# Weaving the first 100 dense row groups of a graph network kernel into its two sorts

## What was changed

A generator `woven` walks the sorting network and puts a "rows" event (one dense group's tick) behind each turn and, between turns, whenever the nominal time since the last tick reaches 5.0 and over 5.0 is left before the next turn. A "copies" event follows behind the next turn or step. By its rules the first sort takes about 62 groups and the second about 29; the rest run in a loop behind the second sort. On each engine a tick works on neighbouring groups (m+1, m, m-1, m-2). The loads start before the sorts. The transposition of `dest_x` moves behind the second sort and its bank 5 result to bank 0, since the banks 2 to 7 now belong to the dense groups.

```diff
+        def took(kind, two):
+            return {"step": 2.6 if two else 1.0, "flip": 0.4, "turn": 0.0}[kind]
+
+        def woven(single_below, first, until, space):
+            events = list(network(single_below))
+            m, since, late = first, 0.0, None
+            for at, (kind, arg, two) in enumerate(events):
+                yield kind, arg, two
+                since += took(kind, two)
+                room = 0.0
+                for k, _, t in events[at + 1:]:
+                    if k == "turn":
+                        break
+                    room += took(k, t)
+                if late is not None and kind != "flip":
+                    yield "copies", late, False
+                    late = None
+                if late is None and m < until and (kind == "turn" or since >= space and room > 5.0):
+                    yield "rows", m, False
+                    late, since, m = m, 0.0, m + 1
+            if late is not None:
+                yield "copies", late, False
...
+        SPACE_1, SPACE_2 = 5.0, 5.0
...
 # TensorE
+            def dense_tick(m):
+                dense_mul(m)
+                if m + 1 < NA:
+                    dense_turn(m + 1, False)
+
+            dense_turn(0, True)
+            pe.wait_ge(w_ready, 1)
...
+            for kind, arg, two in woven(0, 0, NA, SPACE_1):
+                if kind == "rows":
+                    dense_tick(arg)
+                if kind in ("rows", "copies"):
+                    continue
...
+            for m in range(NA_2, NA):
+                dense_tick(m)
...
-            pe.wait_ge(w_ready, 1)
-            dense(0, NA)
 # ScalarE
+            def dense_tick(kind, m):
+                if kind == "rows":
+                    if m >= 2:
+                        dense_apply(m - 2)
+                else:
+                    if m + 1 < NA:
+                        dense_copy(m + 1)
+                    if m >= 1:
+                        dense_root(m - 1)
...
+                if kind in ("rows", "copies"):
+                    dense_tick(kind, arg)
+                    continue
...
-            dense(0, NA)
 # VectorE
+            def dense_tick(m):
+                if m >= 2:
+                    dense_scale(m - 2)
+                if m >= 1:
+                    dense_z(m - 1)
+                if m + 1 < NA:
+                    dense_x(m + 1)
+                if m >= 1:
+                    dense_var(m - 1)
+
+            dense_x(0)
...
+                if kind == "rows":
+                    dense_tick(arg)
...
-            dense(0, NA)
```

More of the change, by code:

```diff
@@ L161, in gnn_kernel @@
         dy = sb("dy", [P, 2, 4, D])
-        dstat_x = sb("dstat_x", [P, 2, 4, 3])
+        dstat_x = sb("dstat_x", [P, DX, 4, 3])
         dstat_z = sb("dstat_z", [P, 2, 4, 3])
@@ L299, in did_v @@
         def did_v(kind, two):
-            return {"step": 5 if two else 2, "flip": 1, "turn": 0}[kind]
+            return {"step": 5 if two else 2, "flip": 1, "turn": 0}.get(kind, 0)
+        def took(kind, two):
[19 more added lines that the diff above has]
+                yield "copies", late, False
         moves = sum(kind != "flip" for kind, _, _ in network())
@@ L306, in gnn_kernel @@
         PACK_V = 9
+        SPACE_1, SPACE_2 = 5.0, 5.0
+        NA_1 = sum(kind == "rows" for kind, _, _ in woven(0, 0, NA, SPACE_1))
+        NA_2 = NA_1 + sum(kind == "rows" for kind, _, _ in woven(LOGN, NA_1, NA, SPACE_2))
         SORT_V = PACK_V + sum(did_v(kind, two) for kind, _, two in network())
@@ L343, in _, with dense_rows_for @@
             sp.dma_start(bias_bc[:, :], b0.partition_broadcast(P)).then_inc(weights_in, 16)
+            def dense_rows_for(m):
+                if m + DX < NA:
+                    load_dense(sp, m + DX)
+                if m >= 2:
+                    store_dense(sp, m - 2)
+            for m in range(DX):
+                load_dense(sp, m)
             sp.wait_ge(guard_set, 1)
@@ L347, in _ @@
             sp.dma_start(keys_dram[P + NSORT:].rearrange("(a f) -> a f", a=1), kbefore[0:1, 0:P]).then_inc(keys_out, 16)
+            for m in range(NA_1):
+                dense_rows_for(m)
             sp.wait_ge(keys_done, 1)
@@ L360, in _ @@
             sp.dma_start(seg_dram.rearrange("(p f) -> p f", f=FREE), seg8[:, :]).then_inc(seg_out, 16)
[L362 to L367, removed]
+            for m in range(NA_1, NA):
+                dense_rows_for(m)
+            store_dense(sp, NA - 2)
+            store_dense(sp, NA - 1)
             def segments(gb, i):
@@ L578, in _ @@
             pe.wait_ge(signs_copied, 2)
[L579 to L620, removed]
             def dense_turn(m, first):
@@ L644, in dense_mul @@
                     mm.then_inc(dmul, 1)
+            def dense_tick(m):
[4 more added lines that the diff above has]
+            pe.wait_ge(w_ready, 1)
+            nv, buf, other = PACK_V, sort_a, sort_b
+            for kind, arg, two in woven(0, 0, NA, SPACE_1):
[3 more added lines that the diff above has]
+                    continue
+                if kind == "turn":
+                    pe.wait_ge(sort_v, nv)
+                    for h in range(2):
+                        for a in range(A):
+                            mm = pe.transpose(bank[h][:, a * P:(a + 1) * P], buf[:, h, a * P:(a + 1) * P], ident[:, :])
+                    mm.then_inc(sort_turned, 1)
+                nv += did_v(kind, two)
+                if kind != "flip":
+                    buf, other = other, buf
@@ new lines, in _ @@
+            pe.wait_ge(carry_v, 1)
+            pe.transpose(bank[0][:, 0:P], carry_a[:, :], ident[:, :]).then_inc(carry_turned, 1)
+            pe.wait_ge(carry_v, 2)
+            pe.transpose(bank[1][:, 0:P], carry_b[:, 0:P], ident[:, :]).then_inc(carry_turned, 1)
+            pe.wait_ge(facts_done, 1)
+            pe.wait_ge(dxt_copied, 2 * min(NA_1, NA - 1) + 2)
+            for n, t in enumerate((sort_out[:, 0, :], flag_x, sort_spare[:, 1, :], partner_x)):
+                for a in range(A):
+                    mm = pe.transpose(bank[n][:, a * P:(a + 1) * P], t[:, a * P:(a + 1) * P], ident[:, :])
@@ new lines, in _ @@
+            mm.then_inc(facts_turned, 1)
+            pe.wait_ge(index_done, 1)
+            nv, buf, other, nturn = 1, pair_in, sort_out if pair_in is sort_spare else sort_spare, 0
+            for kind, arg, two in woven(LOGN, NA_1, NA, SPACE_2):
+                if kind == "rows":
+                    dense_tick(arg)
+                if kind in ("rows", "copies"):
+                    continue
+                if kind == "turn":
+                    nturn += 1 + two
+                    pe.wait_ge(pair_v, nv + two)
+                    for h in range(1 + two):
+                        for a in range(A):
+                            mm = pe.transpose(bank[h][:, a * P:(a + 1) * P], buf[:, h, a * P:(a + 1) * P], ident[:, :])
+                    mm.then_inc(pair_turned, 1)
+                nv += did_v(kind, two)
+                if kind != "flip":
+                    buf, other = other, buf
@@ new lines, in _ @@
+            pe.wait_ge(pair_copied, nturn + 16)
+            pe.matmul(bank[0][:, 0:1], ident[:, P // 2:P // 2 + 1].to_broadcast([P, P]), start_x[:, 0:1],
+                      start=True, stop=True).then_inc(split_got, 1)
+            pe.wait_ge(starts_set, 1)
+            for n, t in enumerate((start_x, dest_x)):
+                for a in range(A):
+                    mm = pe.transpose(bank[n][:, a * P:(a + 1) * P], t[:, a * P:(a + 1) * P], ident[:, :])
+            mm.then_inc(starts_turned, 1)
@@ L651, in dense @@
                     dense_mul(m)
-            pe.wait_ge(w_ready, 1)
-            dense(0, NA)
+            pe.wait_ge(dapplied, 2 * NA)
+            pe.wait_ge(starts_done, 1)
             def gather_sums(i, q):
@@ L801, in _ @@
             act.copy(signs[:, 4:LOGN - LOGF], bank[2][:, 0:(LOGN - LOGF - 4) * P:P]).then_inc(signs_copied, 1)
[L802 to L834, removed]
             def dense_copy(m):
@@ L859, in dense_apply @@
                         ins.then_inc(dapplied, 1)
+            def dense_tick(kind, m):
[7 more added lines that the diff above has]
+                        dense_root(m - 1)
+            dense_copy(0)
+            nv, nturn, ncopy, buf, other = PACK_V, 0, 0, sort_a, sort_b
+            for kind, arg, two in woven(0, 0, NA, SPACE_1):
+                if kind in ("rows", "copies"):
+                    dense_tick(kind, arg)
+                    continue
+                if kind == "turn":
+                    nturn += 1
+                    act.wait_ge(sort_turned, nturn)
+                    for h in range(2):
+                        act.copy(other[:, h, :], bank[h][:, :]).then_inc(sort_copied, 1)
+                    ncopy += 2
+                elif kind == "step":
+                    act.wait_ge(sort_v, nv)
+                    act.wait_ge(sort_copied, ncopy)
+                    act.copy(other[:, 1, :], buf[:, 1, :]).then_inc(sort_copied, 1)
```

(83 more changed lines are left out.)

## What the kernel has to compute

```python
h = x @ W.T + b
x = _layernorm(x + segment_sum(h[dst], src))           # layer 0, on the edges
def spmm(z):
    out = zeros_like(z).at[dst].add(z[src])
    return out.at[src].add(z[dst])
zs = [x, spmm(x), spmm(spmm(x)), spmm(spmm(spmm(x)))]
x = _layernorm(x + einsum('knf,kfo->no', stack(zs), weights))
```

## Baseline

| stretch (us) | what runs | length (us) | VectorE busy (us) | TensorE busy (us) | granted clock |
|---|---|---|---|---|---|
| 0 to 326 | first sort | 326 | 272.20 | 31.81 | 0.53 |
| 326 to 385 | facts | 59 | 46.85 | 4.82 | 0.53 |
| 385 to 541 | second sort | 156 | 122.29 | 17.30 | 0.50 |
| 541 to 1007 | 100 dense groups | 466 | 297.76 | 444.96 | 0.99 |

### One profiled run, no edit

The page is one execution under the profiler, slowest core; times in us unless marked ns, Lnnn a source line. Parts: engine busy times, 40 slices in busy tenths (PEclk is TensorE's granted clock), DMA queues, the critical chain, the costliest instruction groups (busy, mean ns, idle before and its releaser), DMA issues.

```text
span 4416.0 us, 69196 instructions
## 1 busy us (share of the span) xinstructions
PE 3531.2 (80%) x17711; PEld 3063.0 (69%) x17711; DVE 2224.5 (50%) x5155; ACT 1480.1 (34%) x3543; POOL 2330.7 (53%) x2386
## 2 busy tenths in 40 slices
PE   0110199999999999998999979999788888788880
PEld 0000188888888888886888868888677777677770
DVE  9788766666776666672111101111255555455550
ACT  2330166664444444442222212222122222355550
POOL 0002000006777777774777757777465655565667
PEclk5555599999999999999999989999899999899995
DMA  0001066665777777775999969999688888799994
GB/s 17 0 3 47 0 224 229 231 231 182 211 211 213 214 209 213 211 212 163 316 318 315 318 214 317 315 317 317 195 252 250 255 255 252 261 349 350 355 343 166
DMA packets 514260, 999.18 MB, mean 226 GB/s; under 512 B 75471, under 2 KB 256811, under 8 KB 507863
## 3 DMA queue, kind: packets, MB, share of 16 engines
q1 hardware_dynamic: 372630, 598.95, 40.2%
q0 software_dynamic: 113856, 298.15, 24.0%
q10 hardware_dynamic: 27648, 100.68, 6.0%
HBM read 595.99 MB, written 413.78 MB: 229 GB/s over the span
## 4 chain that ended last, share of the span: by engine, by line
PE 50%; DMA 20%; DVE 11%; issue 8%; POOL 6%; SPq 3%; ACT 2%; DVEq 0%; ACTq 0%; POOLq 0%
PE bank L719 15%; PE bank L642 8%; DMA dx<-in_x_dram 8%; PE bank L722 7%; DMA got<-in_x_dram,index 5%; PE bank L697 5%; PE bank L675 5%; DMA seg_bc<-seg_dram 4%; POOL got L500 4%; PE bank L664 3%; PE bank L630 3%; SPq L406 1%; PE bank L686 1%; DMA own<-x1t_dram 1%; DVE stat L1457 1%
## 5 line engine op out<-in xcount | busy, mean ns | idle before, releaser
L500 POOL DMA_INDIRECT got<-r_dram,index x1176 | 1155.8, 983 | 486.5 <-issue 245.1
L719 PE MATMUL bank<-wk,own 128*128 128x256 f32 x4704 | 1238.7, 387 | 88.1 <-DMA own<-x1t_dram 83.2
L719 PEld LDWEIGHTS bank<-wk,own 128*128 128x128 f32 x4704 | 907.5, 194 | 233.5 <-DMA own<-x1t_dram 100.8
L886 ACT COPY res<-bank 128x512 f32<-128x512 f32 x784 | 455.4, 587 | 1397.6 <-PE bank L722 934.9
L500 POOL DMA_INDIRECT got<-in_x_dram,index x392 | 376.1, 959 | 734.6 <-PE bank L664 653.2
L722 PE MATMUL bank<-got,eq 128*128 128x256 f32 x2352 | 712.9, 385 | 26.0 <-DMA got<-r_dram,index 26.0
L642 PE MATMUL bank<-wk,dxt 128*128 128x256 f32 x3136 | 720.5, 384 | 0.0
L1340 DVE TENSOR_TENSOR eq<-seg_bc,segcol 128x512 f32<-128x512 uint8 x294 | 203.7, 693 | 980.7 <-PE bank L722 490.3
L642 PEld LDWEIGHTS bank<-wk,dxt 128*128 128x128 f32 x3136 | 589.6, 193 | 74.3
L722 PEld LDWEIGHTS bank<-got,eq 128*128 128x128 f32 x2352 | 454.3, 193 | 93.2 <-DMA got<-r_dram,index 25.8
L500 POOL DMA_INDIRECT own<-in_x_dram,index x392 | 388.2, 990 | 122.2 <-issue 119.2
(11 more groups left out here) (250 smaller groups left out, 3323.9 us busy)
## 6 DMA issues: line engine op xcount, KB each, us to landing
r_dram<-res SPq DMA_DIRECT2D x588, 256.0 KB, 4.7
own<-x1t_dram SPq DMA_DIRECT2D x588, 256.0 KB, 5.2
dx<-in_x_dram SPq DMA_DIRECT2D x100, 512.0 KB, 4.2
out_dram<-dy SPq DMA_DIRECT2D x100, 512.0 KB, 2.9
x1t_dram<-x1t SPq DMA_DIRECT2D x196, 256.0 KB
y_dram<-x SPq DMA_DIRECT2D x196, 256.0 KB, 3.2
dx<-in_x_dram ACTq DMA_DIRECT2D x96, 512.0 KB, 7.2
out_dram<-dy ACTq DMA_DIRECT2D x96, 512.0 KB, 6.1
```

The source lines that it names most:

```text
L500: gp.indirect_dma_start(dst, None, table, bass.IndirectOffsetOnAxis(index[:, field, t:t + 1], 0)).then_inc(s, 16)
L719: pe.matmul(o, own[:, j, c * P:(c + 1) * P], wk[:, 3 - s, c, :], start=(c == 0), stop=False)
L886: act.copy(dst[:, 2 * q:2 * q + 2, :].rearrange("p g d -> p (g d)"), bank[b][:, :]).then_inc(w, 1)
```

## Measured

New time over old: 1.0106, so slower.

The kernel became slower: 4472.68 us (median of 4 runs, 4468.67 to 4475.73) against 4426.19 us in the runs of before beside it, a ratio of 1.0106 with a 95% interval of 1.0093 to 1.0118. The profiled execution has a span of 4466.7 us, 50.7 us more than before.

The account below looks back on a forecast made before the run. VectorE bounds the sorts, TensorE the dense stretch. Removing 424 us, adding 238 and 76 us in the sorts and 20 for the last groups nets -90; 65 for the clock leaves about -28: 4395 us, range 4330 to 4470.

Parts of the forecast that it names:

- this chain: In a tick: scaling on ScalarE 1.0 us, 4.4 us multiplying and turning on TensorE, ScalarE's copies and root, then payload copy.
- a tick between steps at 7.7 us: In the first sort: two steps with a tick take 7.7 us instead of 3.5, 4.2 us more for each of 48.
- about 1.6 us more where the clock is low: Ticks in the sorts: a gap of some 3.6 us halves TensorE's clock for about 3.4 us, costing about 1.6 us.
- the other side: Sorts: every tick starts at low clock, payload copy waits; sorts grow more than the dense stretch shrinks, about 4465 us; slower 0.28.
- about 2.6 for each of 14 turn ticks: First sort: a tick at a turn, where VectorE idled 3.24 us, adds about 2.6 us at full clock.
- 65 us for the clock: Ticks in the sorts: 65 us come back if half of them meet the low clock.
- 238 + 76 + 65: Sorts' growth: 238 us first sort; 76 us second (29 ticks, one-wide steps needing no payload copy); 65 us low clock.
- 424 - 20: Dense stretch: moving about 91 groups removes 424 us; the last nine, with a longer chain each, cost about 20 more.
- the forecast -28 us: Whole kernel: the net change left, about -28 us, after the low clock's cost.
- -90 + 65: Whole kernel: net -90 us at full clock, of which the low clock in half of the ticks takes back 65 us.
- The chances of 0.55 to 0.28: Whole kernel: chance 0.55 of faster and 0.28 of slower, with 0.17 for within 0.3%.
- the one that the prediction had read it from: TensorE in the trace of before: a gap of some 3.6 us dropped the clock to half for about 3.4 us.

## Afterwards

### Why the prediction was wrong

**The main cause.** The change moved 89 of the 100 dense groups into the sorts, where VectorE sets the pace; each group's share of the work on the engines is a tick. In a tick TensorE multiplies one group before it turns (transposes) the next. ScalarE's copy of that turned group stands ahead of the sort's own payload copy, without which VectorE cannot end a step of the sort, and VectorE waits for it, 203.3 us in the first sort. With the turning put ahead of the multiplication, and no other edit, that wait was 11.0 us and the kernel took 4190.65 us in place of 4472.68 us (the multiplications, now closer together, shortened as well). The gain that the change was good for was thus lost to a new wait, by the order of two blocks on an engine that is not the bottleneck. The loop that the change took apart had them the other way round: there TensorE turned group m+1 before it multiplied group m.

**What the prediction had right.** It named this chain (scale, multiply, turn, copy, root, payload copy) and priced a tick between steps at 7.7 us with its two steps at full clock, and about 1.6 us more where the clock is low. The trace shows 7.83 us (348.42 to 356.25 us) and 9.53 us (356.25 to 365.78 us), with multiplications of 3.69 and 5.38 us. It also named the other side in one sentence, that every tick starts at the low clock and the payload copy waits behind it each time, with 4465 us. The waits came, and the time, 4472.68 us, lies near; but 44 of the 100 multiplications ran at full clock, so the nearness of that figure is in part luck.

The Trainium skill, page "PSUM — Partial Sum Buffer", section "Engine vs sequencer instructions", says that ScalarE's and VectorE's queues are strict FIFO and that TensorE's multiplications start in program order. For ScalarE the trace agrees: a payload copy whose input VectorE had finished by 341.4 us started only at 347.77 us, right behind a copy and a root that had nothing to do with the sort.

**The step that failed: the price of a tick behind a turn, "about 2.6 for each of 14 turn ticks".** The mechanism was right and this term was mis-sized. A turn is where TensorE transposes the sort's own two halves; 14 of the 62 ticks of the first sort stand right behind one. Before the change VectorE was idle there, so the prediction let the tick cost only 2.6 us, and 1.6 us more for the low clock in half of all ticks. Measured, the stretch from one turn to the next grew by 5.3 us where one step lies between (5.51 to 10.83 us) and by 6.2 us where two do (7.65 to 13.86 us). The turns that bound the second stretch, before and then after:

```profile
133.58 1.97 PE L585 MATMUL bank<-ident,sort_b 128*128 128x128 f32 x8 [18.20 <-DVE sort_b L1048]
141.23 1.97 PE L585 MATMUL bank<-ident,sort_a 128*128 128x128 f32 x8 [5.69 <-DVE sort_a L1078]
...
264.60 1.97 PE L658 MATMUL bank<-ident,sort_b 128*128 128x128 f32 x8 [5.65 <-DVE sort_b L1132]
278.46 1.09 PE L658 MATMUL bank<-ident,sort_a 128*128 128x128 f32 x8 [2.76 <-DVE sort_a L1206]
```

In most of these ticks TensorE comes out of a pause (4.88 us ahead of the turn at 335.53 us), turns the keys in 1.97 us at the lower clock, pauses another 2.00 us, and then multiplies almost wholly at the lower clock: in 11 of the 14 the multiplication took 5.9 to 6.7 us, in the other three 3.69, 5.11 and 5.57 us.

What the 14 ticks cost together can be estimated. From its first turn on, the first sort grew from 216.5 to 443.4 us, by 226.9 us. Of its 27 ticks between steps there, 13 multiplied at full clock and 14 partly at the lower one; at 4.5 and 6.2 us (7.83 and 9.53 us less 3.36 us for two steps without a tick, 1.68 us each) they make about 144 us. The other 82 us fall to the 14 ticks behind turns, 5.9 us each, where the prediction had 36 us and some 11 us for the clock.

**What the low clock did.** In all the dense multiplications grew by 117.8 us (362.1 to 479.9 us), of which a part was hidden; the prediction had 65 us for the clock. With 24 idle transpositions on TensorE behind each tick, so that its pauses were shorter, the multiplications gave back 61.5 us and the kernel 60 us; it then took 4412.83 us, 0.998 of the time before. So with about half of that growth gone the change is a draw. The order weighs more: at nearly the same granted clock in the first sort that sort took 608 us with the idle transpositions (0.93) and 455 us with the turning first (0.92). What the change would take in its own order with no low clock at all no run shows.

**The smaller terms.** The sorts grew by 435 us (332.6 and 102.4) where the prediction had 238 + 76 + 65 = 379 us: 56 us short, of which the ticks behind turns in the first sort make about 35, by the estimate above. For the second sort it argued that most steps need no payload copy; there VectorE waited 33.0 us for ScalarE's root instead, which stands behind the same copy of the turned group. The dense loop shrank by 384 us where it had 424 - 20 = 404 us: 11 groups and not nine were left, and they took 80.3 / 11 = 7.3 us each. Together 76 us, which is the step from the forecast -28 us to the +48.8 us at the start of the gather stages. The prediction's own sum also slipped: half of 91 ticks at 1.6 us are 73 us and not 65, and -90 + 65 is -25 and not -28. With both put right the sum is -17 us, so neither turns the sign.

**What was in the forecast's own reach.** A net of -28 us stood as the difference of two sums near 400 us; an error of 7% in one of them turns its sign, and the sorts grew by 15% more than the sum for them. The chances of 0.55 to 0.28 were too sure of it.

**What it was not.** VectorE's own added work did not make the loss, though it is part of the sorts' growth: with 105 us of its statistics left out the kernel gained 14 us, and the wait for the payload grew by 50 us in the first sort alone.

### What to carry to other kernels

When work of another stage is woven into a loop, follow each helper engine's queue in order and ask what stands ahead of the copy that the bottleneck engine waits for; put first on the feeding engine what that queue needs first (here the turning, 1.04 us, ahead of the multiplication, 3.69 us or more). When work is taken out of a loop, keep that loop's order of blocks or ask what the new order costs. Count the price of TensorE's lower clock for every kind of place where the bursts land, since a burst can cost more in one place than in another: here up to 6.7 us behind a turn, and 3.69 or 5.38 us in the regular row between turns. When a forecast is the small difference of two large sums, the range and the chances should show it.

### What was not expected of the hardware

The clock also fell where the pauses were shorter than the one that the prediction had read it from, 3.63 us ahead of 3948.73 us in the trace of before. In the loop behind the sorts, TensorE's pauses ahead of the multiplications are only 2.10 us, and most of these bursts ran in 3.69 us, but not all. The timeline of the kernel after, and the windows around the same burst (the clock is the third number from the end):

```profile
994.15 3.69 PE L637 MATMUL bank<-wk,dxt 128*128 128x256 f32 x16 [2.10 <-ACT dy L884]
...
1000.81 5.38 PE L637 MATMUL bank<-wk,dxt 128*128 128x256 f32 x16 [2.10 <-ACT dy L884]
```
```profile
1000.00:1002.00 2.00, 1.19 (x3) 1.04 (x4) 2.00 (x4) 1.40 (x4) 0.00 (x0) 0.71 0.61 231
1002.00:1004.00 2.00, 2.00 (x6) 1.56 (x6) 0.25 (x2) 0.00 (x0) 0.00 (x0) 0.50 0.64 262
1004.00:1006.00 2.00, 2.00 (x10) 1.73 (x9) 0.00 (x0) 0.00 (x0) 0.00 (x0) 0.94 0.00 0
```

In the sorts, bursts behind the same pause of 3.27 us took 3.69 us in one tick and 5.38 us in the next. So a kernel whose bursts come at even distances can pay for the lower clock in some of them and not in others, and the price has to be counted over many bursts of a trace. What decides between two bursts behind equal pauses no run here shows.
